# Graph network in four layers: two ring places packed into each word of the table that the counts stage reads

## What was changed

Two places share one 32-bit word: word k holds place 2k plus 4096 times place 2k+1 (RING * P = 32 * 128 = 4096). TensorE loads 16 words at the head of a turn in place of 32. The place of a product is then calculated from a register as the remainder (even products) or the quotient (odd ones) by 4096. VectorE makes the packed table with one operation more, a multiply and add of pairs.

```diff
-        slotE = carve(hwords, at, [QA], I32, parts=1)
+        pairE = carve(hwords, at, [QA // 2], I32, parts=1)
...
             def count_edges(i):
 
-                _, slots = nc.values_load_multi_w_load_instructions(
-                    slotE[0:1, bass.ds(i * TURN_A, TURN_A)], engines=(mybir.EngineType.PE,), min_val=0,
-                    max_val=(RING - 1) * P,
-                    skip_runtime_bounds_check_because="masked to the ring where the table is made")
+                _, twos = nc.values_load_multi_w_load_instructions(
+                    pairE[0:1, bass.ds(i * TURN_A // 2, TURN_A // 2)], engines=(mybir.EngineType.PE,), min_val=0,
+                    max_val=(RING - 1) * P * (RING * P + 1),
+                    skip_runtime_bounds_check_because="two places masked to the ring where the table is made")
+
+                def slot(k):
+                    here = twos[k // 2] % (RING * P) if k % 2 == 0 else twos[k // 2] // (RING * P)
+                    return nc.s_assert_within(here, 0, (RING - 1) * P,
+                                              skip_runtime_bounds_check_because="masked to the ring where the table is made")
                 for u in range(AOPS):
                     done(pe, "adj_oh", i * AOPS + u)
                     done(pe, "adj_out", i * AOPS + u - 2)
                     for r in range(STA):
                         e, j = divmod(r, GA)
-                        last = pe.matmul(flat[:, bass.ds(slots[u * STA + r], P)], ohA[u][:, 2 * e, :, j],
+                        last = pe.matmul(flat[:, bass.ds(slot(u * STA + r), P)], ohA[u][:, 2 * e, :, j],
                                          ohA[u][:, 2 * e + 1, :, j], start=False, stop=True, skip_group_check=True)
                     last.then_inc(S("adj_sum"), 1)
             groups(pe, count_edges)
...
-            v.tensor_single_scalar(slotE, slot_i[0:1, :], float(P), op=ALU.mult)
+            link(v.tensor_single_scalar(slot_i[0:1, :], slot_i[0:1, :], float(P), op=ALU.mult))
+            twos = slot_i[0:1, :].rearrange("p (k e) -> p k e", e=2)
+            v.scalar_tensor_tensor(out=pairE, in0=twos[:, :, 1], scalar=float(RING * P), in1=twos[:, :, 0],
+                                   op0=ALU.mult, op1=ALU.add)
```

## The program it belongs to

```python
in_idx, kidx, out_idx = src // KVOL, src % KVOL, dst          # KVOL = 125
attn = einsum('phd,phd->ph', nq[out_idx], nk[in_idx] + npos[kidx])
msg = attn[:, :, None] * v[in_idx]
out = segment_sum(msg, out_idx, num_segments=N) @ Wo + bo      # then + x, layer norm
# layer 1: attention with a softmax over each dst; layer 2: an MLP on node pairs; layer 3: mean of x[src]
```

## Baseline

| | |
|---|---|
| time, median of 3 runs | 1772.85 us (1771.69 to 1774.97) |
| the profiled execution | 1773.18 us, span 1771.4 us |
| TensorE matmul busy | 1451.2 us (82% of the span) |
| TensorE weight load busy | 1173.8 us (66%) |
| VectorE busy | 1309.5 us (74%) |
| ScalarE busy | 590.5 us (33%) |
| GpSimd busy | 788.4 us (45%) |
| counts stage, matmuls of L705 | first at 70.5 us, last at 245.0 us |

### Profiler output for the unedited kernel

The page is one execution under the profiler, slowest core; times in us unless marked ns, Lnnn a source line. Parts: engine busy times, 40 slices in busy tenths (PEclk is TensorE's granted clock), DMA queues, the critical chain, the costliest instruction groups (busy, mean ns, idle before and its releaser), DMA issues.

```text
span 1771.4 us, 66175 instructions
## 1 busy us (share of the span) xinstructions
PE 1451.2 (82%) x22752; PEld 1173.8 (66%) x22754; DVE 1309.5 (74%) x3021; ACT 590.5 (33%) x1432; POOL 788.4 (45%) x797
## 2 busy tenths in 40 slices
PE   4766679948888888888725995799999999999786
PEld 2544432337777766667624995699999999999732
DVE  8566665268888888888888999777777777777702
ACT  1355530034444444444422221222322322322200
POOL 1000000027777777777600000477777777777200
PEclk8555569969999999999966998799999999999988
DMA  1000006225555545455401442344444444333130
GB/s 35 5 0 0 0 25 267 97 58 121 118 119 117 116 117 116 119 119 120 109 12 56 139 139 68 87 127 126 128 126 124 128 126 126 95 91 91 51 119 12
DMA packets 221525, 166.03 MB, mean 94 GB/s; under 512 B 121925, under 2 KB 207442, under 8 KB 220213
## 3 DMA queue, kind: packets, MB, share of 16 engines
q1 hardware_dynamic: 156293, 79.70, 16.1%
q10 hardware_dynamic: 40176, 46.88, 10.1%
q0 software_dynamic: 25024, 39.04, 9.0%
HBM read 127.11 MB, written 37.44 MB: 93 GB/s over the span
## 4 chain that ended last, share of the span: by engine, by line
PE 59%; DVE 14%; DMA 11%; issue 8%; POOL 3%; ACT 2%; SPq 2%; DVEq 0%; ACTq 0%; POOLq 0%
PE ps L582 16%; PE ps L912 9%; PE ps L568 6%; PE ps L847 6%; DMA adj<-xl_table,idx 5%; DMA xl_rows<-adj 4%; PE ps L953 3%; PE ps L877 3%; PE ps L705 3%; PE ps L721 3%; DVE low L1363 3%; POOL adj L511 3%; PE ps L731 2%; PE ps L777 2%; ACT adj L1012 2%
## 5 line engine op out<-in xcount | busy, mean ns | idle before, releaser
L511 POOL DMA_INDIRECT adj<-xl_table,idx x374 | 381.2, 1019 | 491.0 <-DMA idx<-srcI 379.1
L511 POOL DMA_INDIRECT adj<-a_table,idx x408 | 402.8, 987 | 375.2 <-DMA a_table<-adj 246.0
L582 PEld LDWEIGHTS ps<-low,adj 128*128 128x128 bf16 x13152 | 450.4, 98 | 67.6 <-issue 38.8
L582 PE MATMUL ps<-low,adj 128*128 128x64 bf16 x13152 | 483.7, 194 | 1.9 <-DVE adj L1427 0.5
L1427 DVE TENSOR_TENSOR adj<-low,adj 128x512 bf16<-128x512 f16 x1104 | 427.3, 418 | 3.4 <-DMA low<-step_ids 3.3
L568 PE MATMUL ps<-low 128*128 x3288 | 417.4, 207 | 7.5 <-DVEq L1641 7.5
L568 PEld LDWEIGHTS ps<-low 128*128 128x128 bf16 x3288 | 291.4, 99 | 12.5 <-issue 7.6
L912 PE MATMUL ps<-low 128*128 128x128 f32 x1088 | 245.8, 308 | 0.0
L1648 DVE TENSOR_TENSOR low<-ps,adj 128x384 f32<-128x384 f32 x136 | 75.8, 558 | 149.3 <-PE ps L877 149.3
L912 PEld LDWEIGHTS ps<-low 128*128 128x128 f32 x1088 | 164.0, 191 | 4.6 <-issue 0.2
L705 PE MATMUL ps<-low 128*128 128x128 bf16 x768 | 109.0, 295 | 65.8 <-issue 61.7
(11 more groups left out here) (320 smaller groups left out, 1843.7 us busy)
## 6 DMA issues: line engine op xcount, KB each, us to landing
low<-step_ids ACTq DMA_DIRECT2D x244, 160.0 KB
xl_rows<-adj SPq DMA_DIRECT2D x136, 128.0 KB
adj<-xl_rows SPq DMA_DIRECT2D x136, 128.0 KB, 2.1
adjacency<-adj SPq DMA_DIRECT2D x8, 2048.0 KB, 9.0
adj<-adjacency SPq DMA_DIRECT2D x96, 128.0 KB
low<-step_ids ACTq DMA_DIRECT2D x35, 192.0 KB
adj<-a_table,idx POOLq DMA_INDIRECT x408
adj<-xl_table,idx POOLq DMA_INDIRECT x374
```

Source lines behind the costliest of these rows:

```text
L511: pool.indirect_dma_start(dst(r, j), None, table[:, :], bass.IndirectOffsetOnAxis(idx[u][:, r * G + j:r * G + j + 1], 0)) \
L582: last = pe.matmul(kv[s % SLOTS][:, C:2 * C], ohS[s % SLOTS][:, b, :], table(part, b), start=b == 0 and part == 0, stop=b == NB - 1 and pa ...
```

## A guess before measuring

TensorE, its sequencer without lead over the array, was taken to set the counts stage's turn: 1.25 us saved on loads less 0.3 us added arithmetic, net 0.95 us x 24 = 23 us off, giving 1751 us, range 1722 to 1796.

## Measured

Change in run time: +0.59%.

| | before | after |
|---|---|---|
| time, median | 1774.79 us (11 runs) | 1783.81 us (11 runs) |
| ratio, 95% interval | | 1.0059 (1.0048 to 1.0069) |
| span of the profiled execution | 1771.4 us | 1779.9 us |
| counts stage, first to last product starts | 70.5 to 245.0 us | 68.4 to 251.3 us |

The kernel became 9.0 us slower. The counts stage grew from 174.5 to 182.9 us, by 8.4 us, which is nearly all of it. Around the stage two differences cancel in the profiled executions. It began 2.1 us earlier: the eight matmuls of L689 just ahead of it took 1.89 us in place of 3.59, with a granted clock of 1.00 from 66 to 69 us where it was 0.50 before. And from its last product to the end of the span there are 1526.4 us before and 1528.6 us after; the ten us that begin about 1 us behind the last product had a granted clock of 0.69 before and 0.59 after.

A forecast was written before the change was run, and what follows sets the result against it.

The forecast's parts named there:

- TensorE sets the turn, and its gap at the head is the register loads: Counts stage: ScalarE and VectorE resume only after TensorE delivers; its 2.80 us gap is 32 register loads, at most 87 ns each.
- Halving the loads saves 1.25 us a turn: Head of each of 24 turns: halving 32 loads takes up to 1.4 us, taken as 1.25 us for the loop's share.
- The sequencer has no lead over the array, so a longer address calculation shows in full: Products, 119 ns each: 0.20 us between groups with nothing awaited means added address time is not hidden.
- A remainder or quotient folded into the same instruction costs about 10 ns: Each product's 37 ns register instruction: estimated about 10 ns longer, 0.3 us a turn, from other lines' 42 to 51 ns.
- The way to the slower side: one or two further register instructions for each product, 75 ns, 1800 us: Products: extra instructions add 2.4 us a turn against 1.25 saved, 28 us slower; slower at all given 0.25.
- The clock stays at 0.50; should it rise, up to 30 us more would go: Counts stage: granted clock stays 0.50; denser products raising it would save up to 30 us more, chance 1 in 10.

## Review

### Why the prediction was wrong

The main cause of the outcome: the counts stage is paced by the instruction sequencer of TensorE, which loads the places, calculates each address and issues each product one after another. The change took 16 register loads out of a turn, after which the gap at its head was 0.92 us shorter, and made the address calculation of each of the 32 products 41 ns longer (37 to 78 ns), which cost 1.26 us. A turn went from 7.40 to 7.75 us, 24 turns make 8.4 us, and the kernel was measured 9.0 us slower, 1774.79 to 1783.81 us (ratio 1.0059, 1.0048 to 1.0069).

Step by step, as the prediction of 1751 us went (its own terms give 1750, 0.95 us x 24 less than 1772.85):

- **TensorE sets the turn, and its gap at the head is the register loads.** Right in the main: the load is 2.13 of the gap's 2.80 us, and the rest is other work of the sequencer. With 16 loads a turn and only an addition in half of the products, a turn took 6.65 us and the kernel 1755.43 us, 18.4 us faster than before; ScalarE (4.9 us a turn) and VectorE (4.9 us) didn't take it back.
- **Halving the loads saves 1.25 us a turn.** Too large by a third. It spread the whole 2.80 us gap over 32 loads, at most 87 ns each, less a guess for the loop. The load is an instruction of its own in the trace of before, 2132 ns for 32 words, and 1105 ns for 16: 64 ns a word, 1.03 us for 16. Of that 0.92 us reached the gap, because the change also put a quotient into the calculation of the table's place, once a turn (59 to 105 ns), and one of the longer product instructions lies in the gap. The prediction had neither.
- **The sequencer has no lead over the array, so a longer address calculation shows in full.** Right. It was read from a gap of 0.20 us between groups in which nothing was awaited. Products with half the weight columns and half the moving columns kept the pace, 4.57 us for 32 against 4.60. And the growth of the register instruction turned up one for one (31 of the 32 lie among the products, the first in the gap):

| added to each product | register instruction | x 32, more than before | 32 products took | more than before |
|---|---|---|---|---|
| nothing (before) | 37 ns | | 4.60 us | |
| an addition, 32 loads kept | 46 ns | 0.29 us | 4.88 us | 0.28 us |
| a remainder, 32 loads kept | 70 ns | 1.06 us | 5.63 us | 1.03 us |
| remainder or quotient of a packed word (the change) | 78 ns | 1.31 us | 5.86 us | 1.26 us |

- **A remainder or quotient folded into the same instruction costs about 10 ns.** This is the step that failed. It is folded into the same instruction, as forecast, but costs 41 ns. The 10 ns came from other lines whose register instructions take 42 to 51 ns, and those rows show no remainder or quotient. With the 32 loads kept, an addition for each product took 1780.13 us, 6.3 us more than before, and that is what the 10 ns fits; a remainder for each took 1801.23 us, 27.4 us more. The term was 0.3 us a turn and measured 1.26. With the loads' term at 0.92 us the sum changes its sign, from 0.95 us less a turn to 0.34 us more; 0.35 was measured.
- **The way to the slower side: one or two further register instructions for each product, 75 ns, 1800 us.** Right in where the danger lay, wrong in form and size: one dearer operation inside the same instruction, 41 ns. The chance of a slower kernel, 0.25, was small for a change whose sign hung on a price that no row showed. By what was measured, the break-even was at 0.92 us / 32 = 29 ns a product.
- **The clock stays at 0.50; should it rise, up to 30 us more would go.** It stayed at 0.50 in both, but for the first products of the changed kernel's profiled execution, which had 1.00 until 69 us. The 30 us do not fit the step above: a stage that the sequencer paces gains nothing from a faster array, and a stretch shown below bears that out.

The trace of the kernel before has the pitch of 119 ns a product, 0.95 us for eight, at a granted clock of 0.50, which is 1.2 GHz. The Trainium skill, page "TensorE: Matmul & The Clock Gate", section "Wait — 56ns, not 53.3ns?", has back-to-back matmuls of 128 columns at 106.7 ns start to start while the array is at 1.2 GHz. That figure alone would have put the array close to the pace of 119 ns; the unchanged pace of the quarter-size products, 4.57 us for 32 against 4.60, shows that the array isn't what sets it.

The clock is no help to such a stage either, as far as a short stretch shows it. In the kernel with 32 loads and an addition for each product, the second turn began at the full clock. Its first four weight loads took 0.49 us there, and 0.48 us at a clock of 0.50 in a later turn, with register instructions of 46 ns in both:

```profile
75.10:75.70 0.60, 0.56 (x4) 0.46 (x4) 0.00 (x0) 0.00 (x0) 0.00 (x0) 1.00 0.00 0
75.13 0.49 PEld L709 LDWEIGHTS ps<-low 128*128 128x128 bf16 x4 [2.64 <-issue]
...
113.70:114.30 0.60, 0.52 (x5) 0.48 (x5) 0.00 (x0) 0.00 (x0) 0.00 (x0) 0.50 0.00 0
113.78 0.48 PEld L709 LDWEIGHTS ps<-low 128*128 128x128 bf16 x4 [3.00 <-issue]
```

The Trainium skill, "Advanced Engine Details and Errata", section "Clock Domains", says that TensorE's sequencer isn't behind the gate that slows the array. These four products agree with it; no run here had a whole turn at the full clock.

One reading of the trace misleads in the changed kernel: it says that VectorE ended TensorE's gap, 42.7 us in all. A kernel with 16 loads and cheap addresses had the same label on its gap and was 18.4 us faster; the marks that the first product needs had been finished long before. The wait of 1.88 us is the load of 1.1 us with what surrounds it on the sequencer.

### What to carry to other kernels

Where matmuls take their addresses from registers, count what the engine's sequencer does for each: here it was 64 ns for each word loaded and 37 ns for a multiply and add, and a remainder added 33 ns where an addition added 9 to 14. Before a table is packed, price the unpacking for each use against the loading for each word, and take both prices from rows of the very operation; if none has it, the sign is open. Look at the place in the table too: a loop index that is halved there costs a quotient in every turn. A small idle time between groups whose waits are long satisfied is a sign that the sequencer sets the pace, and shrinking the matmuls tests it.

### What the runs showed of the hardware

- A load of registers from SBUF by TensorE is one instruction: 2132 ns for 32 words, 1105 ns for 16, which is 64 ns for each word more.
- A remainder by 4096, a power of two, had a price of its own among the register operations: 33 ns beside 9 to 14 ns for an addition. With the packed table the product's instruction took 73 to 93 ns, with remainders (median 78 ns) and quotients (79 ns) alike, and a quotient by 2 in the calculation of the table's place took that one from 59 to 105 ns.
- At a granted clock of 1.00 four products with register addresses kept the pace that they have at 0.50: 0.49 us against 0.48 for their weight loads.
- The records of matmuls and weight loads don't measure the array's work at such a pace: with half of the columns a weight load's record became longer, 135 ns against 113 (medians), at the same pitch.
